# One sequence per packing step in the first FFN, and an earlier start on the second attention's first two sequences

### What is the reference?

```python
# FFN: 16 experts, 4 chosen for each token
scores = sigmoid(flat @ Wg.T)
topk_idx, topk_w = _route(scores, bias_corr)
hid = relu(einsum('th,eih->eti', flat, W1)) ** 2
y = einsum('eti,ehi->eth', hid, W2)
out = einsum('eth,te->th', y, cw) + shared      # cw holds topk_w
...
# attention b, in chunks of 128
q, k, v = x @ Wq + bq, x @ Wk + bk, x @ Wv + bv
gate = sigmoid(x @ Wg + bg)
attn = softmax(where(causal, q @ k.T * D ** -0.5, -inf))
out = (attn @ v + q @ state) * gate             # state += k.T @ v, chunk by chunk
out = out @ Wo + bo
```

### Which lines change?

In FFN one, `table` is split: `jumps` (tile counts and offsets) and the packing of the lot's first sequence stay in the step in which the lot's ranks are known, each further sequence is packed one step later than the one before it, and the rest of `table` comes in the step after the last. The scatter of a sequence waits for that sequence alone. Sequence 1 is gathered and combined in FFN one as well; before, it was gathered there and combined in iteration -1 of attention b. In attention b, sequence 0's statistics and scales come ahead of the weight arithmetic, its turn (`turn(0)`, `turned(0)`, `turned_low(0)`) ahead of the folded matrix, and half of the subtraction on `wkT` moves from GpSimd to VectorE. Gathers of sequence 2 wait for no combine of attention b.

```diff
         cti = sb("cti", [P, EXPERTS], I32)
-        spare, et, moved = sb("spare", [P, TILES_UP * EXPERTS]), sb("et", [P, TILES_UP]), sb("moved", [P, BATCH * PICKS])
+        spare, et, moved = sb("spare", [P, TILES_UP * EXPERTS]), sb("et", [P, TILES_UP]), sb("moved", [P, PICKS])
         tmp16 = spare[:, 0:EXPERTS * EXPERTS].rearrange("p (i e) -> p i e", e=EXPERTS)
         late = spare[:].rearrange("p (t e) -> p t e", e=EXPERTS)
-        posi, posb, posc = (sb(n, [P, BATCH * PICKS], I32) for n in ("posi", "posb", "posc"))
+        posi, posb, posc = (sb(n, [P, PICKS], I32) for n in ("posi", "posb", "posc"))
...
                 def scatter(s, b, ks):
-                    if s == FIRST1[GROUP1[s]] and b == 0 and ks[0] == 0:
-                        pool.wait_ge(packed, GROUP1[s] + 1)
+                    if b == 0 and ks[0] == 0:
+                        pool.wait_ge(packed, s + 1)
                     for k in ks:
...
                             in_pairs(v, lambda ks: gather(s, v - first, ks))
-                for b in range(TB):
-                    pool.wait_ge(gathered[b], 2 * 16 * TOP_K)
...
-                def table(n):
+                def jumps(n):
                     dve.wait_ge(pos_done, (FIRST1[n] + SIZES1[n]) // DUO)
...
                     seen()
+                    step(nc.vector.tensor_scalar(jump[:], nt[:], float(P), float(REGION), ALU.mult, ALU.subtract))
+                    seen()
+
+                def table(n):
                     step(nc.vector.tensor_tensor(tmp16, tri16[:], nt[:].unsqueeze(1).to_broadcast([P, EXPERTS, EXPERTS]),
                                                  ALU.mult))
-                    step(nc.vector.tensor_scalar(jump[:], nt[:], float(P), float(REGION), ALU.mult, ALU.subtract))
                     seen()
...
-                def pack(n):
-
-                    m = SIZES1[n] * PICKS
-                    w = slice(FIRST1[n] * PICKS, FIRST1[n] * PICKS + m)
+                def pack(s):
+
+                    m = PICKS
+                    w = slice(s * PICKS, s * PICKS + m)
                     shape = [P, m, EXPERTS - 1]
...
-                def combine(b):
-                    dve.wait_ge(gathered[b], 16 * TOP_K)
+                def combine(s, b):
+                    dve.wait_ge(gathered[b], 16 * TOP_K * (s + 1))
                     if b == 0:
...
                     for k in range(TOP_K):
-                        j = b * TOP_K + k
+                        j = s * PICKS + b * TOP_K + k
                         if k:
                             dve.wait_ge(c_step, j)
-                        nc.vector.scalar_tensor_tensor(out=xnext[:, 0, b, :], in0=yg[:, b, k, :], scalar=wall[:, j:j + 1],
-                                                       in1=xnext[:, 0, b, :], op0=ALU.mult, op1=ALU.add).then_inc(c_step, 1)
+                        nc.vector.scalar_tensor_tensor(out=xnext[:, s, b, :], in0=yg[:, b, k, :], scalar=wall[:, j:j + 1],
+                                                       in1=xnext[:, s, b, :], op0=ALU.mult, op1=ALU.add).then_inc(c_step, 1)
...
                         weigh(j)
-                        for made_up in range(len(SIZES1)):
-                            if FIRST1[made_up] + SIZES1[made_up] == DUO * (j + 1):
-                                table(made_up)
-                                pack(made_up)
-                    if G_AT + 2 <= v < G_AT + 2 + TB:
-                        combine(v - G_AT - 2)
+                    for lot, (first, size) in enumerate(zip(FIRST1, SIZES1)):
+                        past_end = T + 1 - PS * (first + size) // DUO
+                        if past_end == 0:
+                            jumps(lot)
+                        if 0 <= past_end < size:
+                            pack(first + past_end)
+                        if past_end == size:
+                            table(lot)
+                    for s, first in ((0, G_AT + 2), (1, G_AT + TB + 5)):
+                        if first <= v < first + TB:
+                            combine(s, v - first)
...
         with nc.Block() as block:
-            def iterations(body):
-
-                for s in range(-2, nseq + 1):
+            def iterations(body, first=-2):
+
+                for s in range(first, nseq + 1):
                     body(s, 0 <= s < nseq, -1 <= s < nseq - 1, s + 2 < nseq)
...
                 def gather(s, b, ks):
-                    pool.wait_ge(c_step, PICKS * (s - 2) + TOP_K * (b + 1))
+                    if s >= 3:
+                        pool.wait_ge(c_step, PICKS * (s - 3) + TOP_K * (b + 1))
                     for k in ks:
...
                 pool.wait_ge(qk_loaded, 48)
-                nc.gpsimd.tensor_tensor(w.wkT[:, :, 0:HL], w.wkT[:, :, 0:HL],
-                                        last_row[:, 1].unsqueeze(2).to_broadcast([P, DT, HL]), ALU.subtract).then_inc(k_ready, 1)
+                nc.gpsimd.tensor_tensor(w.wkT[:, 0:DT // 2, 0:HL], w.wkT[:, 0:DT // 2, 0:HL],
+                                        last_row[:, 1, 0:DT // 2].unsqueeze(2).to_broadcast([P, DT // 2, HL]),
+                                        ALU.subtract).then_inc(k_ready, 1)
                 pool.wait_ge(gv_loaded, 32)
...
                 def body(s, core, front, ahead):
-                    for c, hi in enumerate((w.gh, w.vh)) if s == -1 else ():
-                        act.wait_ge(gv_ready, 2 * (c + 1))
-                        nc.scalar.copy(hi[:], raw[:, c]).then_inc(gv_high, 1)
                     if core:
...
                         route_exp(s - 1)
-                    if ahead:
+                    if s < 0:
+                        if front:
+                            query_out(s + 1, 0)
                         logs(s + 2)
-                    if front:
+                    elif ahead:
+                        logs(s + 2)
+                    if front and core:
                         turned(s + 1)
...
                 nc.scalar.preload_act_table_set("natural_log_exp_and_others")
+                body(-2, False, False, True)
+                turned(0)
                 act.wait_ge(small_loaded, 16)
...
                 nc.scalar.copy(w.ah[:], FB[:, 0].rearrange("p (k h) -> p k h", k=KT)).then_inc(a_high, 1)
-                iterations(body)
+                for c, hi in enumerate((w.gh, w.vh)):
+                    act.wait_ge(gv_ready, 2 * (c + 1))
+                    nc.scalar.copy(hi[:], raw[:, c]).then_inc(gv_high, 1)
+                iterations(body, -1)
...
                         if k:
-                            dve.wait_ge(c_step, j - PICKS)
+                            dve.wait_ge(c_step, j - 2 * PICKS)
                         nc.vector.scalar_tensor_tensor(out=xbuf(s)[:, b, :], in0=yg[:, b, k, :],
...
                 def statistics(s):
-                    at_least(dve, c_step, PICKS * s)
+                    at_least(dve, c_step, PICKS * (s - 1))
                     for b in range(TB):
...
                         softmax_scale(s)
-                    if ahead and s + 2 >= 1:
+                    if ahead and core:
                         combine(s + 2, 0)
...
                         route_root(s - 1)
-                    if ahead and s + 2 >= 1:
+                    if ahead and core:
                         combine(s + 2, 1)
...
                         mixed_low(s, 0)
-                    if ahead and s + 2 >= 1:
+                    if ahead and core:
                         combine(s + 2, 2)
...
                         mixed_low(s, 1)
-                    if ahead and s + 2 >= 1:
+                    if ahead and core:
                         combine(s + 2, 3)
...
                         gate_value(s, 1)
-                    if front:
+                    if front and core:
                         turned_low(s + 1)
...
                 n = 3
+                statistics(0)
+                variance(0)
+                inverse_deviation(0)
                 dve.wait_ge(qk_loaded, 48)
...
                                         last_row[:, 0].unsqueeze(2).to_broadcast([P, DT, HL]), ALU.subtract).then_inc(q_ready, 1)
+                nc.vector.tensor_tensor(w.wkT[:, DT // 2:, 0:HL], w.wkT[:, DT // 2:, 0:HL],
+                                        last_row[:, 1, DT // 2:].unsqueeze(2).to_broadcast([P, DT // 2, HL]),
+                                        ALU.subtract).then_inc(k_ready, 1)
+                turned_low(0)
                 dve.wait_ge(const, 3)
...
                                                op0=ALU.mult, op1=ALU.add).then_inc(bo_ready, 1)
-                statistics(0)
-                variance(0)
                 dve.wait_ge(a_high, 1)
...
                 dve.wait_ge(g_loaded, 32)
-                iterations(body)
+                iterations(body, -1)
...
                         value(s, 1)
-                    if front:
+                    if front and core:
                         turn(s + 1)
...
+                turn(0)
                 pe.wait_ge(q_ready, 1)
```

(2 more changed lines are left out.)

### What does the profiler show before the change?

How to read it: one execution, slowest core, us unless ns; L and a number is a source line. 1 busy time by engine, 2 the same in 40 slices (tenths; PEclk the granted TensorE clock), 3 DMA queues, 4 the chain that set the end, 5 groups by cost and what they waited for, 6 DMA issues and landing times. The chain is left out here.

```text
span 2691.3 us, 50441 instructions
## 1 busy us (share of the span) xinstructions
PE 2349.2 (87%) x15632; PEld 1878.3 (70%) x15632; DVE 1827.2 (68%) x4782; ACT 1485.7 (55%) x2987; POOL 1379.8 (51%) x1593
## 2 busy tenths in 40 slices
PE   5999999999977889989994999999899399999983
PEld 3666666666645677779984777777677298888861
DVE  7776767777637777665555688888786555666654
ACT  3766667676642455457773554444344276666640
POOL 3434435344441735457443544777776165555566
PEclk9999999999987899889997999999999699999996
DMA  5786868778664656559884333445443498888874
GB/s 124 181 211 189 216 163 236 182 194 232 172 170 167 221 182 233 203 199 335 297 294 155 101 106 111 154 154 162 139 149 135 177 314 288 297 307 294 307 250 149
DMA packets 255883, 548.41 MB, mean 204 GB/s; under 512 B 33538, under 2 KB 125700, under 8 KB 254596
## 3 DMA queue, kind: packets, MB, share of 16 engines
q1 hardware_dynamic: 206468, 410.90, 50.1%
q0 software_dynamic: 49152, 134.28, 15.0%
HBM read 267.71 MB, written 276.82 MB: 202 GB/s over the span
## 5 line engine op out<-in xcount | busy, mean ns | idle before, releaser
L395 POOL TENSOR_SCALAR_AFFINE_SELECT a_pt<-a_pt 128x512 f32<-128x512 f32 (+1 forms) x320 | 173.8, 543 | 427.2 <-ACT a_pt L494 426.6
L1032 POOL DMA_INDIRECT slots<-f_xn,k_picks x256 | 261.5, 1021 | 248.2 <-PE f_Z L1540 95.7
L2621 POOL DMA_INDIRECT f_yg<-made,k_picks x256 | 254.5, 994 | 171.5 <-PE f_Z L2814 89.6
L494 ACT ACTIVATE a_pt<-a_S 128x384 f32<-128x384 f32 (+3 forms) x640 | 255.3, 456 | 142.4 <-PE a_S L750 140.9
L1760 POOL DMA_INDIRECT k_yg<-made,k_picks x224 | 224.4, 1002 | 128.1 <-issue 60.8
L629 DVE TENSOR_REDUCE a_mx<-a_FB 128x2 f32<-128x384 f32 (+4 forms) x512 | 271.3, 591 | 17.8 <-PE a_FB L730 17.8
L1770 POOL DMA_INDIRECT slots<-b_staged,k_picks x192 | 195.3, 1017 | 78.3 <-issue 57.9
L728 PE MATMUL a_FB<-a_kb,a_qb 128*128 128x192 bf16 (+4 forms) x1024 | 173.4, 257 | 32.7 <-DVE a_mx L629 24.5
L750 PE MATMUL a_S<-a_qs,a_ks 97*128 97x384 f32 (+3 forms) x640 | 189.4, 377 | 3.3 <-ACT a_pt L494 3.2
L476 ACT ACTIVATE a_qb<-a_qh,a_headmask 128x512 bf16<-128x512 f32 x256 | 182.0, 729 | 0.0
L2746 DVE SCALAR_TENSOR_TENSOR f_cb<-f_yg,k_wall,f_cb 128x256 f32<-128x256 f32 x256 | 124.3, 486 | 83.4 <-DMA f_yg<-made,k_picks 76.2
(11 more groups left out here) (395 smaller groups left out, 6171.0 us busy)
## 6 DMA issues: line engine op xcount, KB each, us to landing
f_xg<-slots SPq DMA_DIRECT2D x164, 512.0 KB, 6.1
made<-f_ye SPq DMA_DIRECT2D x164, 512.0 KB, 3.9
slots<-a_zeros SPq DMA_DIRECT2D x16, 2560.0 KB, 10.8
a_ks<-turned SPq DMA_DIRECT2D x96, 256.0 KB, 7.6
a_qs<-turned SPq DMA_DIRECT2D x192, 128.0 KB, 8.1
a_xin<-in_x SPq DMA_DIRECT2D x16, 512.0 KB, 14.0
turned<-a_kh SPq DMA_DIRECT2D x32, 256.0 KB, 2.6
turned<-a_kl SPq DMA_DIRECT2D x32, 256.0 KB, 2.9
```

The source lines that it names most:

```text
L395: ins = nc.gpsimd.affine_select(out=v[:, :, 0:P], in_=v[:, :, 0:P], compare_op=ALU.is_ge, fill=0.0, base=0, pattern=[[0, nh], [1, P]], cha ...
L494: nc.scalar.activation(pt[:, u % 4, b * w:(b + 1) * w], S[:, s_bank[2 * u + b], 0:w], ACT.Exp).then_inc(e_done, 1)
L1032: nc.gpsimd.indirect_dma_start(out=slots[GROUP1[s]][:, :], out_offset=bass.IndirectOffsetOnAxis(ap=picks[:, i:i + 1], axis=0), in_=xn[:, s ...
L2621: nc.gpsimd.indirect_dma_start(out=yg[:, b, k, :], out_offset=None, in_=made[s // BATCH][:, :], in_offset=bass.IndirectOffsetOnAxis(ap=pic ...
```

### What were the times without the change?

| what | value |
|---|---|
| median of 3 runs | 2673.39 us (2672.3 to 2680.75) |
| the profiled execution, time / span | 2692.99 us / 2691.3 us |
| TensorE matmul busy | 2349.2 us, 87% of the span |
| VectorE busy | 1827.2 us, 68% |
| ScalarE busy | 1485.7 us, 55% |
| GpSimd busy | 1379.8 us, 51% |

### What happened to the run time?

Change in run time: -0.77%.

The kernel took 2651.52 us (median, 2648.64 to 2665.33) where the one before took 2673.39: 0.9923 of the time, interval 0.9898 to 0.9948, some 21 us. The profiled execution of the changed kernel took 2665.33 us, 14 us over its median.

A forecast was written before the change was run, and what follows sets the result against it. TensorE was held up by VectorE's work in FFN one and by a late first product in attention b. Gains of 10 and 15 us sum to 25: 2673.4 - 25 = 2648 us, between 2632 and 2662 us.

The forecast's parts named there:

- the two places that were named: TensorE's waits for VectorE in FFN one, 10 us to gain net, and the start of attention b, 15 us.
- The packing, predicted 12 us: FFN one: packing one sequence per step shortens TensorE's waits for VectorE, 12 us back before 2 us for the moved combine.
- three stops of TensorE: FFN one: stops of some 10 us behind VectorE's table and packing of four sequences; 4 us each expected back net.
- the sum by stop lengths: FFN one: three stops of some 10 us, 4 us each expected back net, so 12 us.
- The way to slower: Packing and table stall several FFN steps, attention b's start becomes a gather wait: about 2682 us; slower by over 0.3%: 0.03.
- Sequence 1's combine in the FFN's last steps: Last steps of FFN one: some 8 us more VectorE work, mostly into gaps, taken as 2 us cost.
- The start of attention b: Sequence 0's first product starts near 1463 us, 20 us earlier; 15 us of that counted as kept.
- the gathers of sequence 2: Attention b: they start hardly 4 us earlier, their combines precede sequence 0's work on VectorE; so 15 of 20 us count.

### Why was the prediction right, and what it had wrong?

The kernel gained 21 us where 25 were predicted, inside the range, and in the two places that were named. The main cause is two separate gains. With the packing alone the kernel took 0.9964 of the time before, 9.6 us less; with the combine of sequence 1 moved and attention b's start reordered, but the old packing, 0.9951, 13.1 us less. They add to 22.7 us.

**The packing, predicted 12 us: right in size, half wrong in mechanism.** The prediction took three stops of TensorE, near 11 us at the longest, and expected 4 us of each back as shorter waiting. The stages with one packing per step (three profiled kernels) take 493.5 to 498.8 us from the first lot's tile count to the first combine, those with the old packing and nothing else in that stage (three) 506.1 to 512.0 us: on average 497.0 against 508.3, 11.3 us. But up to the last lot's ranks TensorE idled just as long in the two profiles compared, 31 us, in more and shorter stops instead of a few long ones. It was busy for 285.8 us instead of 296.4, for the same number of products, since its granted clock was 0.96 of full instead of 0.91: behind a stop of 9 to 11 us it ran at the lower of its two levels (1.2 GHz, not 2.4), and the 16 products of an expert step took up to 3.62 us instead of 1.95. That pair exaggerates, since two other kernels with the old packing were busy for 290 us there. Averaged over the three kernels of each kind the busy time gives 6.2 us here and the idle time 2.3, and behind the last ranks the idle time 2.8. So shorter waiting gave 5.1 us and the clock 6.2, and that the sum of 12 us came out is partly luck: the step that failed is the sum by stop lengths, which left the clock out. What shows the clock's part is the kernel before with nine unused products put into each of the three stops, whose length stays: 10.4 us faster (0.9961), the granted clock up to the last ranks again 0.96. With 16 such products, which lasted 13.9 us and overran the stop, it was 0.2% slower.

The Trainium skill, "TensorE: Matmul & The Clock Gate", Part 1, says that the throttled state is the default and that activity releases it. These traces agree: 3.62 us for 16 products behind an idle stop, 1.95 us behind one that unused products filled.

**The way to slower, that the larger sum of packing work would stall several steps,** did not come true. VectorE was busy for 254.1 us up to the last ranks instead of 245.8, and one packing took 2.4 us where 2.3 were estimated. TensorE does stop more often, 11 times instead of 4 for the copy of a turned tile, but never for longer than 4.8 us.

**Sequence 1's combine in the FFN's last steps, predicted to cost 2 us:** right. That stretch took 79.6 to 81.0 us in the four kernels that have it and 77.5 to 78.6 us in the four that do not.

**The start of attention b, predicted 20 us earlier for the first product and 15 us kept: near in size, but what took back the rest was something else.** The first product came 16.3 us earlier (25.7 us after the first weight load instead of 42.0) and 13.2 us were kept at sequence 0's first output (61.2 us instead of 74.4). The larger part is the removed combine: moved alone, it brought that output from 74.4 to 66.2 us, and the new order at the start the other 5.0 us. The 4 us that the first product lacks of the 20 are ScalarE's order: the second half of the query is copied out behind the statistics of sequence 1, and TensorE idles for 7.45 us.

The prediction laid the loss behind the first product to the gathers of sequence 2. In the changed kernel VectorE waited only 0.6 us for them. The 3.1 us went to the clock again: behind those 7.45 us idle, TensorE's first 28 products took 7.40 us at a granted clock of 0.58, where they had taken 4.41 us at 1.00. The gathers are the next bound, close behind. With the second copy put first, the product came after 19.3 us and at the full clock, and the output still after 60.6 us, since VectorE then waited 7.7 us for the gathers. So the prediction named a limit that is there, but it did not see the one that acted.

After the start nothing is given back: the rest of attention b took 576.8 us against 576.4, and what follows it 599.3 us in both.

### What carries over to other kernels?

A long stop of TensorE can cost more than its length. So it can pay to cut one long block of another engine into pieces even where the sum of the waits hardly changes; count the time of the products behind the stop too. When work ahead of a pipeline's first product is shortened, look for the next input that arrives on its own schedule (here the gathered rows): it bounds what can be kept. And look first for an operation that can leave the start altogether: here the moved combine brought 8 us, the new order of the rest 5.

### What did the runs show of the hardware?

The clock fell not only behind stops. In the run with 16 products per stop, the window from 1014.3 to 1024.3 us shows TensorE busy throughout and a granted clock of 0.83:

```profile
1014.30:1024.30 10.00, 10.00 (x53) 6.91 (x53) 4.21 (x18) 3.78 (x7) 1.94 (x2) 0.83 0.93 329
```

```profile
1013.07 3.64 PE L1499 MATMUL f_FB<-f_wg,f_xT 128*128 128x16 f32 x32
1016.56 5.38 PE L1507 MATMUL f_FB<-f_xT,f_wexp 128*128 128x512 f32 x8
```

It follows the router's 32 products of 16 columns; the 8 products behind them took 5.38 us, against 3.60 us elsewhere. The kernel before shows the same pair at 1027.16 us (3.64 and 5.38 us), so it is not the unused products that do it. No run took these narrow products away, so that they are the cause is not shown.

At the start of attention b, two tiny operations on VectorE stretched while GpSimd subtracted large tiles. In the changed kernel:

```profile
1428.09 0.16 DVE L2167 TENSOR_TENSOR b_var<-b_stats 128x4 f32<-128x4 f32 x1
...
1442.91 2.39 POOL L1813 TENSOR_TENSOR b_gl<-b_raw,b_gh 128x1024 fp32r<-128x1024 f32 x1
1442.97 2.35 DVE L2167 TENSOR_TENSOR b_var<-b_stats 128x4 f32<-128x4 f32 x1
...
1445.36 2.27 DVE L2169 TENSOR_SCALAR b_mean<-b_mean 128x4 f32<-128x4 f32 x1
```

The operation of L2167 took 0.16 us alone and 2.35 us when it began just behind a GpSimd subtraction of 2.39 us; the next, with GpSimd's second subtraction of 2.34 us under way, 2.27 us. Together they lengthen by 4.3 us the chain that TensorE then waited 7.45 us for. The Trainium skill, "SBUF — State Buffer", section "SBUF: two separate sides", says that GpSimd shares one pair of ports with those VectorE operations that have two inputs in SBUF or run in a mode with two ports, as an exclusive lock held for a whole instruction. The trace agrees for the first of the two operations, which has two such inputs; in which mode the second ran, no view shows.

A product of 128 x 128 by 512 columns in f32 took 0.87 us at the full clock (13.90 us for 16, which the trace lists as 32).
